# Deciding the path early, fusing the first pass's feature loops, and moving the penalty comparisons ahead of the row split in a five-pass graph kernel

### What does this kernel compute?

```python
h = relu(layernorm(x)); x = x + GAT(relu(GAT(h)))       # passes 1 and 2
x = x + relu(GCN(relu(layernorm(x))))                    # pass 3
x = x + GATv2_graphnorm(relu(layernorm(x)), edge_attr)   # pass 4
x = x + attention(relu(layernorm(x)))                    # pass 5
# one GAT pass:
h = (x @ W).reshape(n, H, C)
alpha_s = sum(h * a_src, -1); alpha_d = sum(h * a_dst, -1)
e = leaky_relu(alpha_s[src] + alpha_d[dst], 0.2)
m = segment_max(e, dst); e = exp(e - m[dst])
alpha = e / (segment_sum(e, dst) + 1e-16)
out = segment_sum(alpha[:, :, None] * h[src], dst) + bias
```

### What was edited?

Three things move; no operation is added, removed or resized.

- The load of the 208 quarter indices is issued first, with a semaphore of its own, and DVE makes the decision from them ahead of the wait for x.
- ACT and PE no longer run normalization and transposes in a loop of their own ahead of the branch. Inside the branch, ACT now does normalize(b), hidden(b-1), table(b-2), and PE does turn_hidden(b), table(b-1), in one loop each. PE's wait for the prepared weights now stands ahead of the transposes too.
- On DVE, penalties() is called ahead of split_windows(GAT1) and not behind it.

```diff
-        FIRST, LOADS = 6, 6
+        FIRST, LOADS = 5, 6
@@ sync
+            sp.dma_start(quarters[:, :, :], quarter_edges.rearrange("p (n u) -> p n u", n=2)).then_inc(quarters_loaded, 16)
             sp.dma_start(x[:, :, :], x_in.rearrange("(p i) f -> p i f", i=NI)).then_inc(x_loaded, 16)
             sp.dma_start(cst[:, :], consts[:, :]).then_inc(first_loaded, 16)
             sp.dma_start(vec[:, :], vectors[:, :]).then_inc(first_loaded, 16)
-            sp.dma_start(quarters[:, :, :], quarter_edges.rearrange("p (n u) -> p n u", n=2)).then_inc(first_loaded, 16)
@@ tensor
-            for b in range(NB):
-                turn_hidden(GAT1, b)
...
                 pe.wait_ge(prepared, 2)
-                for b in range(NB):
-                    table(GAT1, b)
+                for b in range(NB + 1):
+                    if b < NB:
+                        turn_hidden(GAT1, b)
+                    if b >= 1:
+                        table(GAT1, b - 1)
                 tables_done(GAT1)
@@ scalar
             for b in range(NB):
                 deviation(GAT1, b)
-            for b in range(NB + 1):
-                if b < NB:
-                    normalize(GAT1, b)
-                if b >= 1:
-                    hidden(GAT1, b - 1)
-            act.wait_ge(first_loaded, 16 * FIRST)
...
-                for b in range(NB):
-                    table(GAT1, b)
+                for b in range(NB + 2):
+                    if b < NB:
+                        normalize(GAT1, b)
+                    if 1 <= b < NB + 1:
+                        hidden(GAT1, b - 1)
+                    if b >= 2:
+                        table(GAT1, b - 2)
+                act.wait_ge(first_loaded, 16 * FIRST)
                 softmax_pass(GAT1)
@@ vector
+            dve.wait_ge(quarters_loaded, 16)
+            link(v.tensor_tensor(span[:, :], span[:, :], qfirst[:, :], ALU.subtract))
+            link(v.tensor_reduce(narrow[:, :], span[:, :], AX_X, ALU.max))
+            v.tensor_scalar(narrow[:, :], narrow[:, :], NARROW.nodes, None, ALU.is_lt).then_inc(narrow_known, 1)
             dve.wait_ge(x_loaded, 16)
             statistics()
             dve.wait_ge(first_loaded, 16 * FIRST)
-            link(v.tensor_tensor(span[:, :], span[:, :], qfirst[:, :], ALU.subtract))
-            link(v.tensor_reduce(narrow[:, :], span[:, :], AX_X, ALU.max))
-            v.tensor_scalar(narrow[:, :], narrow[:, :], NARROW.nodes, None, ALU.is_lt).then_inc(narrow_known, 1)
-
...
                 dve.wait_ge(loaded, 16 * LOADS)
+                penalties()
                 split_windows(GAT1)
-                penalties()
```

More of the change, by code:

```diff
@@ L328, in build @@
         first_loaded = sem("first_inputs_loaded")
+        quarters_loaded = sem("quarters_loaded")
         x_loaded = sem("x_loaded")
```

### Where does the old version spend its time?

One profiled execution on the slowest core, in us unless ns is written; L12 is line 12 of the kernel. 1 busy time (PEld: TensorE's weight loads), 2 busy tenths in 40 slices (PEclk: granted clock), 3 DMA queues, 4 the chain that ended last, 5 costly groups with the idle time before them and its releaser, 6 DMA issues. The chain is left out here.

```text
span 3015.2 us, 57877 instructions
## 1 busy us (share of the span) xinstructions
PE 2197.9 (73%) x15547; PEld 1875.1 (62%) x15573; DVE 1565.9 (52%) x4901; ACT 673.8 (22%) x2153; POOL 2074.6 (69%) x2142
## 2 busy tenths in 40 slices
PE   2777787848777876677777766888888647766777
PEld 2666666736666665566666655677676536655666
DVE  5444444334444445222222258877877567777775
ACT  3212222122212221222222222433434420000000
POOL 3777777477777775677777737777777157777772
PEclk7555555555555555555555566777777565555555
DMA  3222222122222220434433323343333055555552
GB/s 119 56 55 54 54 54 54 35 54 55 54 54 54 54 54 24 124 121 124 122 119 120 117 85 107 116 120 112 117 118 110 4 170 158 153 153 157 153 154 68
DMA packets 189880, 285.33 MB, mean 95 GB/s; under 512 B 78814, under 2 KB 117341, under 8 KB 189548
## 3 DMA queue, kind: packets, MB, share of 16 engines
q0 software_dynamic: 73216, 165.41, 20.1%
q1 hardware_dynamic: 101196, 96.69, 10.4%
q10 hardware_dynamic: 15392, 22.38, 2.4%
HBM read 245.88 MB, written 38.38 MB: 94 GB/s over the span
## 5 line engine op out<-in xcount | busy, mean ns | idle before, releaser
L677 POOL DMA_INDIRECT gathered_rows<-gather_table,src_index x2080 | 1997.8, 960 | 706.8 <-issue 616.8
L875 PE MATMUL bank<-one_hot,messages 128*128 128x42 f32 x3328 | 746.4, 400 | 29.8 <-DVE messages L1641 11.7
L875 PEld LDWEIGHTS bank<-one_hot,messages 128*128 128x128 f32 x3328 | 694.9, 309 | 74.7 <-DVE acc L1661 38.9
L879 PE MATMUL bank<-one_hot,weights_and_max 128*9 128x42 f32 x3328 | 290.2, 261 | 0.0
L1246 ACT ACTIVATE chunk_weights<-diff 64x129 f32<-64x129 f32 (+1 forms) x104 | 32.5, 312 | 1078.7 <-DVE diff L1787 1078.7
L983 PEld LDWEIGHTS bank<-one_hot,gathered_rows 128*128 128x128 f32 x832 | 186.1, 329 | 113.3 <-issue 85.6
L1710 DVE TENSOR_TENSOR scores_sum<-bank,gathered_rows 128x64 f32<-128x64 f32 x52 | 13.3, 256 | 464.4 <-DMA gathered_rows<-gather_table,src_index 459.6
L983 PE MATMUL bank<-one_hot,gathered_rows 128*128 128x42 f32 x832 | 197.3, 417 | 73.8 <-DMA gathered_rows<-gather_table,src_index 71.2
L1641 DVE TENSOR_TENSOR messages<-gathered_rows,bank 128x512 f32<-128x512 f32 x364 | 236.6, 673 | 26.1 <-ACT weights_and_max L1250 24.1
L891 PE MATMUL bank<-constants,scores 128*64 128x128 f32 (+1 forms) x104 | 39.3, 378 | 263.0 <-DVE scores L1698 147.4
L879 PEld LDWEIGHTS bank<-one_hot,weights_and_max 128*9 128x9 f32 x3328 | 209.0, 122 | 32.5
(11 more groups left out here) (220 smaller groups left out, 3188.2 us busy)
## 6 DMA issues: line engine op xcount, KB each, us to landing
gathered_rows<-gather_table,src_index POOLq DMA_INDIRECT x2080
one_hot<-one_hots_kept SPq DMA_DIRECT2D x52, 336.0 KB
edge_attr_ring<-in_edge_attr_dram SPq DMA_DIRECT2D x26, 512.0 KB
one_hot_t<-one_hots_t_kept_bf SPq DMA_DIRECT2D x312, 42.0 KB
one_hots_t_kept<-edge_features ACTq DMA_DIRECT2D x104, 84.0 KB
one_hots_kept<-one_hot ACTq DMA_DIRECT2D x26, 336.0 KB, 2.5
one_hot_t<-in_edge_attr_t_dram SPq DMA_DIRECT2D x52, 128.0 KB
edge_attr_ring<-in_edge_attr_t_dram SPq DMA_DIRECT2D x52, 128.0 KB, 2.6
```

What stands on the lines that cost most here:

```text
L677: g.indirect_dma_start(vring[:, par * GT + k, 0:ROWF[q]], None, gtab[q][:, :], bass.IndirectOffsetOnAxis(ap=idx_all[:, gr * GT + k:gr * GT ...
L875: mm(sums_of(path, u, j, ZR)[0], msg[:, u % 2, j, :], ones[j], start=j == 0 or path is WIDE, stop=j == QT - 1 or path is WIDE)
L879: last = mm(sums_of(path, u, j, ZR)[1], wm[:, gr.par, k, :], ones[j], start=j == 0 or path is WIDE, stop=j == QT - 1 or path is WIDE)
```

### What were the times without the change?

| what | value |
|---|---|
| time of the profiled execution, its span | 3016.99 us, 3015.2 us |
| busy share of the span: PE, POOL, DVE, ACT | 73%, 69%, 52%, 22% |
| first statistics of x on DVE (x has landed) | 7.11 us |
| DMA engines busy with the loads until about | 18.7 us |
| first normalization on ACT | 15.02 us |
| decision known (L1455 ends) | 16.71 us |
| first and last transposes on PE (L778) | 18.23 us, ended by 28.94 us |
| first copy of transposes on ACT (L1160) | 19.36 us, after 1.17 us of idleness |
| DVE free after its preparation (L1470 ends) | 19.30 us |
| table products on PE (L797) | 29.59 to 38.01 us |
| split of the window rows on DVE (L1558 to L1561), second half ends | 39.28 us |
| penalties on DVE (L1476 to L1497) | 39.20 to 60.76 us |
| first one_hot of the pass on DVE (L1612) | 69.09 us |
| first scores on DVE (L1710) | 75.10 us |
| last gather of pass 1; first of pass 2 | 574.67 us; 635.16 us |

### What was predicted before the run?

The prediction took pass 1 to be bound by POOL issuing gathers, 1.25 us each. It took 10.3 us (penalties) plus 2.5 us (gather table), 12.8 us, off 3018.3, giving 3005.5 us, range 3001.5 to 3009.5.

### Faster or slower?

The edit hardly moved the run time (-0.38%).

The changed kernel takes 3006.94 us (median of 6 runs, 3005.05 to 3008.14) where the kernel before takes 3019.2 us (median of 6, 3017.4 to 3021.09), 12.3 us less. The ratio is 0.9962 with a 95% interval of 0.9951 to 0.9973: faster by 0.38%. The forecast was 3005.5 us, in a range of 3001.5 to 3009.5. The profiled execution took 3007.0 us, its span is 3005.2 us.

What follows compares the result with a forecast made beforehand.

Steps and rivals of the forecast that it cites:

- The gathers set the end of pass 1: Pass 1: POOL issuing gathers, 1.25 us each, is the bound, so time won at their start moves the pass end equally.
- The penalties held up the first gathers, worth 10.3 us: Start of pass 1: seven gathers beside DVE's penalties take 19.42 us, not 8.75; earlier penalties win 10.7 us, 10.3 taken.
- The table would be ready 2.5 us earlier: Gather table before pass 1: with ACT as limit of one loop, the last copy ends near 35.8 us, 2.5 us earlier.
- The later window table costs nothing: DVE's window split ends near 42.5 us, not 39.3, but first scores still wait for the sixteenth gather, near 62 us.
- All of what pass 1 gains reaches the end: Passes 2 to 5 move earlier by as much as the end of pass 1 does.
- the sum of 12.8 us: Whole kernel: 10.3 us from the penalties plus 2.5 us from the gather table, off 3018.3 us.
- The rival: First gathers slow without penalties, ACT's branch eats the 2.5 us: about 3018 us, no change; chance of within 0.2% 0.06.

### Why was the prediction right, and which term was off?

The main cause of the gain is that pass 1 is paced by POOL issuing 416 gathers, one each 1.25 us without any other wait, and that the change keeps DVE's penalty comparisons from holding up the first ones, and lets the first one start earlier. In two profiles of the changed kernel the last gather of pass 1 starts 15.2 and 13.1 us earlier (574.67 us before, 559.46 and 561.54 us after): 8.9 us of that in both by not being held up, 5.75 and 4.95 us by starting earlier. The kernel takes 12.3 us less (3019.2 to 3006.94 us); beside a second set of runs of the kernel before it took 13.9 us less (3023.17 to 3009.29 us).

Point by point:

- **The gathers set the end of pass 1: right.** After the change they take 950 ns each with 0.30 us between them, as before, and nothing else ends a gap. Kernels with other starts bear it out. By the last gather of pass 1 the penalties moved alone gained 10.7 us, the loops and the early decision alone 6.0, the whole change with four more comparisons 4.7, with four reductions in their place 13.2, with the decision put back behind the statistics 13.4, and unaltered 15.2 and 13.1. The medians fell by 10.3, 5.3, 5.7, 12.9, 14.0, 12.3 and 13.9 us against the kernel before beside them.
- **The penalties held up the first gathers, worth 10.3 us: right, and shown, but too large for the whole change.** With the penalties moved alone and nothing else, the gathers ran at full rate from the second on, pass 1's last gather came 10.7 us earlier, and the kernel took 3010.01 us where before took 3020.36. Four extra comparisons put beside the gathers let exactly four gathers pass in 14.6 us, 3154 ns each; four reductions of the same length over the same data let eleven pass, 958 ns each. In the full change the term is 8.9 us and not 10.3, because the gathers start earlier and so meet the last scalings of the penalties: two of them took 1.94 and 1.62 us.
- **The table would be ready 2.5 us earlier: right in kind, too small.** This is the term that was most mis-sized. The last table copy ended 4.7 us earlier (4.25 in the second profile), and the first gather started 5.75 us earlier (4.95). The estimate took 14.9 us of ACT work behind the first copy of transposes plus 1.5 us of waits; the stretch took 14.0 us (19.62 to 33.62 us), 13.3 of work and 0.7 of waits for PE. The estimate priced the copies by their times in the kernel before, where most table copies stood alone; back to back, successive ACT instructions overlap by some 0.1 us. The rest was not foreseen: from the last copy to the first gather 3.6 us passed (3.9 in the second profile) instead of 4.6. Why is not shown; the stores to the gather table were now issued over 11.7 us instead of 7.2 us, but that distance was also 4.2 us with the penalties moved alone. With the loops and the early decision alone the kernel took 3015.11 us against 3020.36.
- **The later window table costs nothing: right.** In the changed kernel the first scores waited 8.56 us for gathered rows, and even with DVE held for another 14.6 us by the reductions the kernel took 3007.49 us. The first scores came 2.6 us behind the start of the sixteenth gather both before (72.52 and 75.10 us) and after (57.87 and 60.51 us), so they do wait for it; the step was read rightly, though the profile before puts their 4.76 us of idleness down to issue.
- **All of what pass 1 gains reaches the end: right on the whole, within what one execution differs from another.** One profiled execution lost 2.7 us between passes 3 and 4, where one more group of eight matmuls ran at 3.78 us instead of 1.99, and 2.6 us behind the last gather; a second execution of the same kernel lost 0.4 us or less in either place, but 1.9 us between passes 1 and 2 and 1.5 us in small parts behind that. Both spans end 10 us below that of the kernel before, whose profiled execution was itself 2.2 us faster than its median. The ratio's interval is 8 to 15 us. That the clock levels account for the difference between the gain of pass 1 and that of the medians is inferred from two profiles, not shown.
- **That the sum of 12.8 us came so near to 12.3 is in part luck.** Its two terms were off in opposite directions, one 1.4 us too large and the other 2.5 to 3.3 us too small; the terms as measured add up to 13.9 and 14.7 us.
- **The rival was rightly given little.** It held that the gathers were slow for a reason of their own and that the branch on ACT ate the rest. The first is refuted above. The second did not happen either, even without the early decision: with the decision put back behind the statistics ACT waited 2.51 us for it and the last table copy came 1.5 to 2.0 us later, still earlier than in the kernel before. The kernel then took 3009.16 us, beside it the changed kernel 3009.29 us, so no gain of the early decision by itself is shown.

The gains of the parts do not add up exactly: 10.7 us for the penalties alone and 6.0 us for the loops alone make 16.7, and together they gave 15.2 and 13.1, since an earlier first gather meets more of the penalties. On top of the moved penalties the loops and the early decision brought the last gather of pass 1 another 2.4 to 4.5 us, which the medians do not resolve (ratios 0.9966 and 0.9962).

On the cause of the hold-up, the Trainium skill, page "SBUF — State Buffer", section "Who interferes with whom", says that DVE and GpSimd share one pair of SBUF ports, and that the one that takes it keeps the other out until its instruction ends. By the same section of the Trainium skill a DVE instruction with two SBUF inputs contends with a GpSimd instruction that reads SBUF, and a reduction never contends on this chip. The times agree with that: gathers ended 0.8 to 1.0 us after each two-input comparison, one for each, and stayed at 958 ns beside reductions. That the ports are the reason no run shows, as none separates the second input from the wide result. The same section of the Trainium skill infers that a two-input instruction leaves descriptor generation alone, since that needs the write side. For the gathers here, whose indices lie in SBUF, the measurement decides otherwise: 3154 ns instead of 958.

### What carries over to other kernels?

Where an engine issues work at a fixed rate through a whole stage, look for whatever lengthens its first few instructions as carefully as for what delays its start: seven long gathers here cost 10.7 us, about twice what the late table did (5 to 6 us). Put wide two-input DVE instructions ahead of the first indirect gather rather than beside it, even if DVE has nothing else to do there. A form that reads one input is not safe by that alone: reductions left the gathers at 958 ns, but one-input scalings of 1.0 us made them 1.6 to 2.1 us long. Size a fused loop by the interval at which the busiest engine starts its instructions back to back (0.39 us for a table copy here), not by the durations that they have when they stand alone (0.51 us), and expect the parts of such a change to overlap.

### What did the runs show of the hardware that was not expected?

- A gather that is issued while a two-input comparison of 3.62 us runs isn't just slowed by a share: it ends 0.8 to 1.0 us after the comparison does, and as the next comparison has begun by then, exactly one gather passes for each.
- Not every DVE instruction does this. Beside a 2.83 us memset of 3328 f32 columns gathers took 0.94 us, beside reductions 0.94 us, beside 1.0 us scalings of bf16 data (one input, a wide result) 1.6 to 2.1 us.
- The stretches between passes are executed with the clock switching between its two levels, and the same kernel took 60.99 and 62.38 us in the one between passes 1 and 2, 62.94 and 60.65 us in the one between passes 3 and 4. From the last gather of pass 5 to the end of the span they took 56.2 and 53.5 us. Differences of 2 us in one profile say nothing about a change.
